# One more row of the last head fetched singly in odd tiles, longer address loads on ScalarE, and three copies moved to VectorE

**Profiler page.** The page is one execution under the profiler, slowest core; times in us unless marked ns, Lnnn a source line. Parts: engine busy times, 40 slices in busy tenths (PEclk is TensorE's granted clock), DMA queues, the critical chain, the costliest instruction groups (busy, mean ns, idle before and its releaser), DMA issues.

```text
span 9966.2 us, 185607 instructions
## 1 busy us (share of the span) xinstructions
PE 6448.1 (65%) x26240; PEld 5229.8 (52%) x26240; DVE 4333.9 (43%) x20554; ACT 4461.5 (45%) x12801; POOL 7476.7 (75%) x7889
## 2 busy tenths in 40 slices
PE   5666666666666666666666666666666666666666
PEld 4555555555555555555555555555555555555554
DVE  4534445344353443444534435344344453443533
ACT  3444444444444444444444444444444444444443
POOL 6777777777777777777777777777777777777776
PEclk7888878888888888888888887888888888888887
DMA  3444333333333333333333343333433333333333
GB/s 101 111 112 112 111 112 111 111 112 111 112 111 111 112 111 112 112 111 112 112 111 111 111 112 111 111 112 111 112 111 111 112 111 111 112 111 112 112 111 92
DMA packets 493197, 1101.82 MB, mean 111 GB/s; under 512 B 178944, under 2 KB 239488, under 8 KB 491776
## 3 DMA queue, kind: packets, MB, share of 16 engines
q0 software_dynamic: 377856, 1032.30, 36.6%
q1 hardware_dynamic: 79104, 37.66, 1.6%
q10 hardware_dynamic: 34816, 17.90, 0.8%
HBM read 1082.99 MB, written 4.19 MB: 109 GB/s over the span
## 4 chain that ended last, share of the span: by engine, by line
POOL 72%; issue 23%; PE 2%; DMA 2%; DVE 1%; POOLq 0%; ACT 0%; DVEq 0%; ACTq 0%
POOL rows L444 72%; PE ps_kv L985 2%; DMA rows<-in_table_dram,row_idx 2%; DVE hid_e L672 0%; PE ps_hid L985 0%; POOLq L440 0%; PE ps_c L985 0%; PE ps_sim L985 0%; POOLq L441 0%; DVE best_u L549 0%; DVE best_u L537 0%; PE ps_at L985 0%; DVE best L545 0%; DVE hid_g L673 0%; DVE pair_left L573 0%
## 5 line engine op out<-in xcount | busy, mean ns | idle before, releaser
L444 POOL DMA_INDIRECT rows<-in_table_dram,row_idx x7872 | 7472.8, 949 | 2445.4 <-issue 2429.2
L985 PE MATMUL ps_kv<-rows,diag 128*128 128x256 f32 x15744 | 4970.5, 478 | 2989.6 <-DMA rows<-in_table_dram,row_idx 2004.4
L985 PEld LDWEIGHTS ps_kv<-rows,diag 128*128 128x128 f32 x15744 | 3680.8, 242 | 3934.2 <-DMA rows<-in_table_dram,row_idx 1748.2
L802 ACT ACTIVATE diag<-ident,row_w 128x128 f32<-128x128 f32 x8192 | 3189.1, 401 | 2787.2 <-issue 2769.2
L467 DVE SCALAR_TENSOR_TENSOR ln_c<-ln_r,ln_ve 128x1 f32<-128x1 f32 x256 | 56.7, 221 | 1412.2 <-ACT ln_r L778 1412.2
L476 DVE TENSOR_TENSOR at_sm<-ps_at,causal 128x256 f32<-128x256 f32 x256 | 108.7, 425 | 1265.1 <-PE ps_at L985 1259.6
L823 ACT ACTIVATE at_p<-at_sm,at_negmax 128x128 f32<-128x128 f32 x512 | 201.2, 394 | 454.1 <-DVE at_negmax L478 362.2
L497 DVE SCALAR_TENSOR_TENSOR edge<-edge_raw 128x64 f32<-128x64 f32 x64 | 14.4, 226 | 816.5 <-ACT edge_raw L846 816.5
L594 DVE TENSOR_TENSOR apart<-ps_pair,top_place 128x640 f32<-128x640 f32 (+1 forms) x256 | 355.3, 1388 | 13.8
L597 DVE TENSOR_REDUCE row_f<-apart 128x32 f32<-128x640 f32 (+1 forms) x256 | 355.0, 1387 | 8.8
L528 DVE MAX8 best<-ps_sim 128x8 f32<-128x128 f32 x1024 | 229.9, 285 | 277.3 <-PE ps_sim L985 272.7
(11 more groups left out here) (152 smaller groups left out, 6777.1 us busy)
## 6 DMA issues: line engine op xcount, KB each, us to landing
side<-in_table_dram SPq DMA_DIRECT2D x23552, 1.0 KB
side<-in_table_dram ACTq DMA_DIRECT2D x17408, 1.0 KB
rows<-in_table_dram,row_idx POOLq DMA_INDIRECT x7872
x_in<-in_x_dram SPq DMA_DIRECT2D x64, 64.0 KB
out_dram<-out_sb SPq DMA_DIRECT2D x64, 64.0 KB
adj_in<-in_adj_dram SPq DMA_DIRECT2D x64, 32.0 KB
wq_pk_sb<-in_wq_pk_dram SPq DMA_DIRECT2D x1, 512.0 KB, 4.1
keys_sb<-in_keysT_dram SPq DMA_DIRECT2D x2, 256.0 KB, 5.3
```

What stands on the lines that cost most here:

```text
L444: pool.indirect_dma_start(out=rows[:, slot, j, :], out_offset=None, in_=table, in_offset=bass.IndirectOffsetOnAxis(ap=row_idx[:, t.p, h, j ...
L802: ins = A.activation(diag[:, h % 2, j, :], ident[:, :], ACT.Copy, scale=row_w[:, t.p, h, j:j + 1])
L985: return T.matmul(out, lhsT, rhs, start=start, stop=stop)
```

**Timings so far.**

- median of 3 runs (lowest to highest): 9964.88 us (9962.68 to 9965.94)
- the profiled execution, its time / its span: 9967.97 us / 9966.2 us
- busy: TensorE, VectorE, ScalarE, GpSimd: 65%, 43%, 45%, 75%
- chain that ended last: GpSimd / issue: 72% / 23%
- mean granted TensorE clock: 0.82
- single fetches issued by SyncE, by ScalarE: 23552, 17408
- the three copies on ScalarE (kT, pT, oT): 256 each, 372 ns each, 95.2 + 95.3 + 95.2 us

**Reference program.**

```python
# per node and each of 8 heads: the 16 best of 128*128 product keys
kv_scores, indices = _pk(x, Wq_pk, pk_keys)          # softmax of the 16 scores, 16 row numbers
ind = indices + arange(HEADS) * NUM_KV
k = einsum('bnhk,bnhkd->bnhd', kv_scores, keys_table[ind])      # rows of 128 floats
v = einsum('bnhk,bnhkd->bnhd', kv_scores, values_table[ind])
sim = where(causal, einsum('bihd,bjhd->bhij', q, k), neg)
out = einsum('bhij,bjhd->bhid', softmax(sim), v)
return out.transpose(0, 2, 1, 3).reshape(b, n, HEADS * DIM) @ Wo
```

**Change tried.** In odd tiles (`t.p == 1`) a sixth row of the last head is fetched singly, so GpSimd gathers 10 of its rows there and 11 in even tiles. SyncE issues 336 fetches in an even tile and 416 in an odd one (368 in each before), ScalarE 304 and 352 (272 before). ScalarE loads up to 32 addresses at a time (12 or 16 before), its fetches are spread evenly over the diagonals of 22 turns, and the first 24 rows of the next tile are fetched in turns 22 and 23. The copies of kT, pT and oT go from ScalarE to VectorE, which makes them at the end of its turn. The last head's rows have semaphores for even and odd tiles.

```diff
-SIDE = 5
-SIDE_GROUPS = ((SIDE, 9), (9, 13), (13, TOPK))
+SIDES = (5, 6)
+SIDE = max(SIDES)
+SIDE_GROUPS = (((5, 9), (9, 13), (13, TOPK)), ((6, 10), (10, 13), (13, TOPK)))
-SP_FETCHES = ([(j, q, q + 32) for j in (0, 1) for q in range(0, P, 32)]
-              + [(4, 0, 32), (4, 32, 64), (4, 64, 96), (4, 96, 112)])
-ACT_FETCHES = ([(j, q, q + 16) for j in (2, 3) for q in (0, 16)]
-               + [(j, q, q + 12) for j in (2, 3) for q in range(32, P, 12)] + [(4, 112, P)])
+SP_FETCHES = ([(j, q, q + 32) for j in (0, 1) for q in range(0, P, 32)] + [(4, 0, 32), (4, 32, 64), (4, 64, 80)],
+              [(j, q, q + 32) for j in (0, 1, 4) for q in range(0, P, 32)] + [(5, 0, 32)])
+ACT_FETCHES = ([(2, 0, 24), (2, 24, 56), (2, 56, 88), (2, 88, 108), (2, 108, P)]
+               + [(3, q, q + 32) for q in range(0, P, 32)] + [(4, 80, 112), (4, 112, P)],
+               [(2, 0, 24), (2, 24, 56), (2, 56, 88), (2, 88, 108), (2, 108, P)]
+               + [(3, q, q + 32) for q in range(0, P, 32)] + [(5, q, q + 32) for q in range(32, P, 32)])
...
+def spread(n, places):
+    return [n * (i + 1) // places - n * i // places for i in range(places)]
...
-        T_FETCHES = tuple(range(21))
+        T_FIRST_FETCHES = (22, 23)
+        T_FETCHES = tuple(range(22))
...
# vector engine, in step()
+                    if of:
+                        if part == 0: copy_kT(of, k)
+                        if part == 2: copy_pT(of, k)
+                        if part == 3: copy_oT(of, k)
...
# scalar engine
+            def begin_fetches(t):
+                act.wait_ge(side_ready, t.n + 1)
+                act.wait_ge(side_done, t.n + 1)
+                act.sem_inc(side_go, 1)
+
+            def fetches(t, loads):
+                for j, q0, q1 in loads:
+                    picks = addresses(mybir.EngineType.Activation, t, j, q0, q1)
+                    for q in range(q0, q1):
+                        fetch(act, t, j, q, picks[q - q0]).then_inc(act_landed[t.p], 16)
+                        yield
+
-            def diagonals(t, h, group, between=None):
+            def diagonals(t, h, group, copies=iter(()), count=0):
                 j0, j1 = ROW_GROUPS[group]
...
-                for j in range(j0, j1):
+                for j, n in zip(range(j0, j1), spread(count, j1 - j0)):
                     ins = A.activation(diag[:, h % 2, j, :], ident[:, :], ACT.Copy, scale=row_w[:, t.p, h, j:j + 1])
...
-                    upto = q1 if j == j1 - 1 else min(q1, q + 2)
-                    for q in range(q, upto):
-                        fetch(act, tf, jf, q, picks[q - q0]).then_inc(act_landed[tf.p], 16)
-                    q = upto
+                    for _ in range(n):
+                        next(copies)
...
             def step(prev, t, nxt):
+                copies, counts = fetches(t, ACT_FETCHES[t.p][1:]), spread(ACT_ROWS[t.p] - FIRST_ROWS, len(T_FETCHES))
                 for turn in range(TURNS):
                     h, group = divmod(turn, NG)
+                    if nxt and turn == T_FIRST_FETCHES[0]:
+                        begin_fetches(nxt)
+                        copies, counts = fetches(nxt, ACT_FETCHES[nxt.p][:1]), spread(FIRST_ROWS, 2)
...
-                        if part == 0: copy_kT(of, k)
                         if part == 1: scores_exp(of, k)
-                        if part == 2: copy_pT(of, k)
-                        if part == 3: copy_oT(of, k)
...
# tensor engine, in weigh()
-                pe.wait_ge(rows_landed[h][group], (t.n + 1) * (16 * (j1 - j0)))
+                if h == SIDE_HEAD:
+                    pe.wait_ge(last_landed[t.p][group], (t.i + 1) * (16 * (j1 - j0)))
+                else:
+                    pe.wait_ge(rows_landed[h][group], (t.n + 1) * (16 * (j1 - j0)))
...
-                    pe.wait_ge(sp_landed[t.p], (t.i + 1) * (16 * SP_ROWS))
-                    pe.wait_ge(act_landed[t.p], (t.i + 1) * (16 * ACT_ROWS))
-                    for j in range(SIDE):
+                    pe.wait_ge(sp_landed[t.p], (t.i + 1) * (16 * SP_ROWS[t.p]))
+                    pe.wait_ge(act_landed[t.p], (t.i + 1) * (16 * ACT_ROWS[t.p]))
+                    for j in range(SIDES[t.p]):
```

More of the change, by code:

```diff
@@ L30 @@
 SIDE_HEAD = H - 1
-SIDE = 5
-SIDE_GROUPS = ((SIDE, 9), (9, 13), (13, TOPK))
+SIDES = (5, 6)
+SIDE = max(SIDES)
+SIDE_GROUPS = (((5, 9), (9, 13), (13, TOPK)), ((6, 10), (10, 13), (13, TOPK)))
 ROW_BYTES = 2 * D * 4
-SP_FETCHES = ([(j, q, q + 32) for j in (0, 1) for q in range(0, P, 32)]
-              + [(4, 0, 32), (4, 32, 64), (4, 64, 96), (4, 96, 112)])
-ACT_FETCHES = ([(j, q, q + 16) for j in (2, 3) for q in (0, 16)]
-               + [(j, q, q + 12) for j in (2, 3) for q in range(32, P, 12)] + [(4, 112, P)])
-SP_ROWS = sum(q1 - q0 for _, q0, q1 in SP_FETCHES)
-ACT_ROWS = sum(q1 - q0 for _, q0, q1 in ACT_FETCHES)
-assert SP_ROWS + ACT_ROWS == SIDE * P
+SP_FETCHES = ([(j, q, q + 32) for j in (0, 1) for q in range(0, P, 32)] + [(4, 0, 32), (4, 32, 64), (4, 64, 80)],
[4 more added lines that the diff above has]
+               + [(3, q, q + 32) for q in range(0, P, 32)] + [(5, q, q + 32) for q in range(32, P, 32)])
+SP_ROWS = [sum(q1 - q0 for _, q0, q1 in f) for f in SP_FETCHES]
+ACT_ROWS = [sum(q1 - q0 for _, q0, q1 in f) for f in ACT_FETCHES]
+FIRST_ROWS = ACT_FETCHES[0][0][2]
+assert [a + b for a, b in zip(SP_ROWS, ACT_ROWS)] == [n * P for n in SIDES]
 TURNS = H * NG
@@ L95, in restart, with pool_groups @@
         self.count = 0
-def pool_groups(h):
-    return SIDE_GROUPS if h == SIDE_HEAD else ROW_GROUPS
+def pool_groups(t, h):
+    return SIDE_GROUPS[t.p] if h == SIDE_HEAD else ROW_GROUPS
+def spread(n, places):
+    return [n * (i + 1) // places - n * i // places for i in range(places)]
 def build(nc, x, adj, gat_wT, gat_a, wq_pk, keysT, wq, table, wo, w_msg, w_upd, bias, wr, br, w1, b1, w2, b2, out):
@@ L276, in build @@
         choice_ready = sem("choice_ready")
-        rows_landed = [sems(f"rows_landed{h}_", NG) for h in range(H)]
+        rows_landed = [sems(f"rows_landed{h}_", NG) for h in range(H - 1)]
+        last_landed = [sems(f"last_landed{p}_", NG) for p in range(2)]
         side_cols = sem("side_cols")
@@ L371, in side_rows @@
                 sp.sem_inc(side_go, 1)
-                for j, q0, q1 in SP_FETCHES:
+                for j, q0, q1 in SP_FETCHES[t.p]:
                     picks = addresses(mybir.EngineType.SP, t, j, q0, q1)
@@ L441, in gathers @@
                     pool.sem_inc(pool_go, 1)
-                    for group, (j0, j1) in enumerate(pool_groups(h)):
+                    landed = last_landed[t.p] if h == SIDE_HEAD else rows_landed[h]
+                    for group, (j0, j1) in enumerate(pool_groups(t, h)):
                         for j in range(j0, j1):
@@ L446, in gathers @@
                                 in_offset=bass.IndirectOffsetOnAxis(ap=row_idx[:, t.p, h, j:j + 1], axis=0),
-                            ).then_inc(rows_landed[h][group], 16)
+                            ).then_inc(landed[group], 16)
             with pool.Fori(0, TILES // 2) as i:
@@ L470, in norm_apply, with copy_kT, copy_pT, copy_oT @@
                 V.tensor_scalar(xn[:, j, :], src, ln_mv[:, j, 0:1], r, ALU.subtract, ALU.mult).then_inc(xn_ready[j], 1)
+            def copy_kT(t, k):
+                dve.wait_ge(at_kT, t.n * 4 + k + 1)
+                V.tensor_copy(kT_sb[:, :, :], ps_at[:, 0:2, :]).then_inc(at_kT_done, 1)
+            def copy_pT(t, k):
+                dve.wait_ge(at_pT, t.n * 4 + k + 1)
+                V.tensor_copy(at_pT_sb[:, :, :], ps_at[:, 0:2, :]).then_inc(at_pT_done, 1)
+            def copy_oT(t, k):
+                dve.wait_ge(at_oT, t.n * 4 + k + 1)
+                V.tensor_copy(at_oT_sb[:, 2 * k:2 * k + 2, :], ps_at[:, 2:4, :]).then_inc(at_oT_done, 1)
             def scores_max(t, k):
@@ L740, in end @@
             def end(t):
+                copy_kT(t, H // 2 - 1)
                 scores_max(t, H // 2 - 1)
                 scores_norm(t, H // 2 - 1)
+                copy_pT(t, H // 2 - 1)
+                copy_oT(t, H // 2 - 1)
                 t_residual(t)
@@ L782, in copy_xnT @@
                 A.copy(xnT[:, j, :], ps_c[:, 0, :]).then_inc(xnT_ready[j], 1)
-            def diagonals(t, h, group, between=None):
-                j0, j1 = ROW_GROUPS[group]
[L789 to L798, removed]
+            def begin_fetches(t):
[9 more added lines that the diff above has]
+            def diagonals(t, h, group, copies=iter(()), count=0):
+                j0, j1 = ROW_GROUPS[group]
                 if group == 0 and h % QUAD == 0:
                     act.wait_ge(choice_ready, t.n * 2 + h // QUAD + 1)
-                for j in range(j0, j1):
+                for j, n in zip(range(j0, j1), spread(count, j1 - j0)):
                     ins = A.activation(diag[:, h % 2, j, :], ident[:, :], ACT.Copy, scale=row_w[:, t.p, h, j:j + 1])
@@ L812, in copy_kv @@
```

(31 more changed lines are left out.)

**Outcome.** The kernel now needs 4.0% more time.

The changed kernel takes 10359.1 us (median of 4 runs, 10357.48 to 10359.41) against 9963.78 us before: ratio 1.0396, 95% interval 1.0378 to 1.0414. It is slower by 395 us, 6.2 us a tile.

What follows compares the result with a forecast made beforehand. The prediction took GpSimd's serial gathers as the bound: 40.1 us off that path gives 9924.8 us, and about 7 us given back at the end leads to 9931 us, range 9920 to 9958.

Steps and rivals of the forecast that it cites:

- The gain from the gathers: On GpSimd's path: one gather fewer in every second tile, 32 x 1.254 = 40.1 us off.
- SyncE in odd tiles: SyncE's last rows land after GpSimd's last gather; overrun about 10 us, hidden except in the last tile, about 7 us back.
- The 7 us: At the last tile's end: 18.9 us for 48 more fetches against a 13 us margin less 2; about 7 us back.
- SyncE's time for a pair of tiles: SyncE's fetches, 132 us in even and 163.5 us in odd tiles: 296 us in some 307, not the bound.
- ScalarE "should not hold GpSimd": ScalarE's queue: 12 us more fetches per tile, less 4.5 us of copies and half its address loads; GpSimd not held.
- the 56 fetches that ScalarE issues more in a tile: ScalarE's added fetches, average per tile, at 214 ns each: 12 us.
- the loads of addresses: On ScalarE: it loses half of its address loads; no size in us given.
- The strongest other way: Odd tiles' overrun reaches GpSimd through the slots: 32 x 10 us back, ending near 10,245 us; slower given 0.08.
- The copies on VectorE: Twelve copies of 372 ns (4.5 us) move from ScalarE to VectorE, 43% busy; should not hold GpSimd.

**Why the prediction was wrong.**

**The cause.** The added single fetches fill ScalarE's stream and delay the rows, and TensorE's wait for the rows then stands in series with that stream. The four runs of the changed kernel with its fetches full or cut, all with 32 gathers less:

| | SyncE cut to 336 / 368 or 288 | SyncE full, 336 / 416 |
|---|---|---|
| ScalarE cut to 272 a tile | 9923.3 us | 9934.8 us |
| ScalarE full, 304 / 352 | 9971.3 us | 10359.1 us |

(In the upper left SyncE makes 368 fetches in odd tiles, in the lower left 288.) ScalarE's full load alone costs 48 us, SyncE's alone 11.5, both together 436: neither makes the loss alone. With ScalarE full and SyncE cut the gathers go by 308.0 us a pair of tiles, a little over their own pace (307.2 with both cut): ScalarE has no room left. Its waits for other engines, counted between its instructions, add up to 21 us a pair there and to 66 with both cut. With both full, rows land 7 us after their issue in place of 1.2, TensorE stands 7.3 us a tile before the last group (468.8 us in all), and ScalarE, which copies that head before it goes on, waits 349.1 us for heads, where it waited 38.9 with SyncE cut. That is 9.7 us a pair more (310.2 over 32). The gathers of the changed kernel went by 319.5 us a pair (10272.5 less 49.8, over 32), 11.5 more. Issuing adds to it: with both queues full a fetch took ScalarE's queue 237 ns on average, with SyncE cut 229, about 5 us over the 656 fetches of a pair. (The terms don't add up exactly: a wait is counted from the last calculation, so that fetches go out in it, and some of ScalarE's other waits got shorter.) Where ScalarE had room, as long a wait of TensorE (473.0 us) cost nothing.

**The gain from the gathers** was forecast as 40.1 us, 32 gathers of 1.254 us. That step held: with the fetches of both queues cut to about those of the kernel before, the kernel took 9923.3 us, 40.0 less.

**SyncE in odd tiles** was forecast to end late, by about 10 us, hidden in all tiles but the last, with some 7 us given back at the end. With ScalarE's fetches cut that is what the runs show: SyncE's last fetch 13 us behind the last gather, GpSimd waiting 2.1 us in all, and 11.5 us given back. (The 7 us took the margin from the last of the ten multiplications on the last tile's single rows, at 9927.6 us; the first, which does the waiting, began at 9925.55.) In the kernel as changed it isn't hidden, since ScalarE had no room.

**SyncE's time for a pair of tiles** was forecast as 296 us of some 307, from the fetches alone. That term was too small. SyncE's waits for the choice of rows (us in total, times, longest), with ScalarE's fetches cut, in the changed kernel, and in the changed kernel with fetches of 64 bytes, in this order:

```profile
SPq L384 <- DVE side_at L643: 68.4, 20, 50.4
...
SPq L384 <- DVE side_at L642: 232.8, 33, 51.7
...
SPq L384 <- DVE side_at L643: 260.4, 33, 51.7
```

The longest wait is the first, at the start. Without it 0.6, 5.7 and 6.5 us a pair are left, of 307.1, 319.5 and 315.6, so SyncE's own stream, with what it loads and stores between the fetches, took about 306.5, 313.8 and 309.1 us. So SyncE had hardly any room either, and in the changed kernel its own stream is longer than the gathers' 307.2. Its last rows are among those that TensorE waits for. But by itself it didn't set the pace: it still waited for the choice of rows, and with 64 bytes, where it needed only 309.1 us, the kernel still took 10236 us.

**ScalarE "should not hold GpSimd"** is the main step that failed, in its price and in what it was compared with. It put the 56 fetches that ScalarE issues more in a tile at 214 ns, which is how long the DMA instruction sits in the queue, not how often one can be issued. ScalarE's timeline shows the period of a diagonal with its fetches; with two in the kernel before:

```profile
4005.17 0.40 ACT L802 ACTIVATE diag<-ident,row_w 128x128 f32<-128x128 f32 x1 [0.24 <-issue]
4005.24 0.52 ACTq L359 DMA_DIRECT2D side<-in_table_dram  x2
4005.80 0.40 ACT L802 ACTIVATE diag<-ident,row_w 128x128 f32<-128x128 f32 x1 [0.24 <-issue]
```

and with three in the changed one:

```profile
4216.73 0.40 ACT L840 ACTIVATE diag<-ident,row_w 128x128 f32<-128x128 f32 x1 [0.54 <-issue]
4216.81 0.82 ACTq L372 DMA_DIRECT2D side<-in_table_dram  x3
4217.67 0.40 ACT L840 ACTIVATE diag<-ident,row_w 128x128 f32<-128x128 f32 x1 [0.54 <-issue]
```

0.63 us against 0.94: a fetch costs 0.31, so 56 cost 17.4 us a tile, not 12. It also took the loads of addresses to be halved in cost; they were halved in number. The same line of both kernels, before and after (ns min/median/max):

```profile
L353 ACTq TENSOR_LOAD <-side_at x1344: 948/973/1407, 70.4 to 9912.8; - x192
```

```profile
L366 ACTq TENSOR_LOAD <-side_at x736: 1265/2202/2440, 71.6 to 10283.3; - x184
```

21 loads of 0.97 us were 20.4 us a tile, 11.5 of 2.2 us are 25.3. With 4.5 us of copies gone, these prices make ScalarE's tile 17.8 us longer, where the forecast's terms come to about 3 us shorter. The two traces show less than the prices, as part of the issuing runs beside calculations: without its waits for other engines ScalarE's stream went from 267 to 292 us a pair, 12 us a tile. And no room was set against it: in the trace before, ScalarE's last fetch of a tile went out about 1 us ahead of the last gather, and 11 to 14 us later it began the next tile's. Its busy share, 45%, hid that, since no issue and no load is in it.

**The strongest other way** was named as SyncE's overrun reaching GpSimd through the slots, ending near 10,245 us. A wait at the last group did reach GpSimd, through ScalarE's order of work: of GpSimd's 394 us of waiting 185.5 are for slots, and 208.7 for the choice of rows, which comes late too.

**The copies on VectorE** were rightly given no price: alone on the kernel before they make no difference (9962.1 against 9963.3 us).

**Open.** Why rows land 7 us late when both queues run without a pause isn't settled. It isn't the bytes: fetches of 64 bytes came as late (7.2 us). It isn't the number in a tile: with 640 a tile, of which SyncE makes 288 in odd ones, the delay was still 3.9 to 6.2 us, and with 688 in odd tiles and ScalarE's cut it was 1.6 to 1.7. In the runs with the delay ScalarE's waits for other engines add up to 21 to 29 us a pair, in the kernel before to 41 and with ScalarE's fetches cut to 65; whether its steadier issuing makes the delay isn't shown. A run with both queues full and the delay alone taken away doesn't exist, so that the delay is the larger part of the 436 us rests on the traces' sums, not on a run of its own. The size of a fetch has a part: with 64 bytes, at the same delay, 123 of the 436 us were gone.

**What to carry to other kernels.**

Price work on an issuing queue by the period between its issues plus its register loads, and set it against that queue's idle time in one tile, not against the engine's busy share. In this kernel an engine whose stream just filled the tile turned a wait in it into time of the kernel, while as long a wait cost nothing where the engine had room. When two queues are loaded at once, test each alone and both, as neither alone shows the loss.

**What was not expected of the hardware.**

- 1 KB fetches issued without a pause by both queues, 4.4 a microsecond beside a gather each 1.3 us on average, went out 7 us after issue; at 4.15 a microsecond with pauses it was 1.2 us. Fetches of 64 bytes at the same count changed nothing in that, though the kernel took 123 us less, and fetches of 2 KB at the old count took 2.0 us and cost no time.
- A load of up to 32 addresses takes ScalarE 2.2 us, one of 12 or 16 takes 0.97 us (medians): these bigger loads saved little per address.
- In the changed kernel 616 of the 704 matmuls on the side rows ran at the lower of TensorE's two granted levels (1.2 GHz), 634 ns each, the others at 2.4 GHz, 379 ns. In the odd tile shown TensorE stood from 4228.15 us, and the granted clock was the higher one until 4233.3 and the lower one from there to 4240.2. Before, 631 of 640 ran at the higher level. The mean granted clock of the run fell from 0.82 to 0.784. With ScalarE's fetches cut 357 of 704 ran at the lower level, and the gathers waited 2.1 us in all.
